# A reordered opening and a reworked routing tail in a fused attention and expert-choice kernel

### What does this kernel compute?

```python
# block 0
h = film(rmsnorm(x, norm1_w), cond, film1_w, film1_b)        # x * (1 + scale) + shift
Q, K, V = h @ q_w + q_b, h @ k_w + k_b, h @ v_w + v_b
attn = softmax(Q @ K.T * D ** -0.5)
x = x + (attn @ V @ proj_w + proj_b)
h = film(rmsnorm(x, norm2_w), cond, film2_w, film2_b)
x = x + gelu(h @ mlp_w1 + mlp_b1) @ mlp_w2 + mlp_b2
# block 1
shift = silu(t) @ W_ada.T + b_ada
h = layernorm(x, ln1_g, ln1_b) + shift
q, k, v = (h @ Wqkv.T)                                       # 16 heads of 64
q, k = layernorm(q, qn_g, qn_b), layernorm(k, kn_g, kn_b)
o = softmax(q @ k.T / sqrt(64)) @ v
x = x + o @ Wout.T
tok = x.reshape(1024, 128)
gate = softmax(tok @ Wgate.T)                                # 8 experts
vals, idx = top_k(gate.T, 128)                               # each expert takes 128 tokens
g = layernorm(tok[idx], mlp_g, mlp_b)
y = gelu(g @ fc1s.T + b1s) @ fc2s.T + b2s                    # per expert
tok = tok.at[idx].add(y * vals)
```

### Which lines change?

In the opening, Wqkv is loaded from SyncE's queue after the first weights and not from ScalarE's; of the constant parts of `k_low` and `q_shift` GpSimd sets one slot, and two DMAs copy it to the others; transposes of the identity that nothing reads (`keep_busy`) stand ahead of the first products; the low half of a weight bank is taken ahead of the softmax scaling; the last three banks of fused weights, wgate's transpose, the norms and one square change places; two low halves of k move from VectorE to GpSimd. In the tail, batch 0's turn and logits stand in the last unit, batch 1's are cut in halves and wait for single chunks, and `keep_busy` stands ahead of and in the digit search. The transposed one-hots are no longer transposed: TensorE multiplies the slot numbers, broadcast, with a bf16 identity (`slot_rows`), which lays a token's slot in every row, and VectorE (experts 0 to 3, `is_equal`) and ScalarE (experts 4 to 7, a square of the difference and a relu of one minus it) compare the rows with their own number. Cut to its core:

```diff
...
+            sp.dma_start(wqkv_raw[:, :, :], Wqkv.rearrange("(c p) d -> p c d", p=P)).then_inc(wqkv_in, 16)
...
+            sp.wait_ge(first_slot_set, 2)
+            for t in (k_low, q_shift):
+                flat = t[HD:P, :, :, :].bitcast(F32).rearrange("p s h n -> p s (h n)")
+                sp.dma_start(flat[:, 1:PAIRS, :], flat[:, 0:1, :].to_broadcast([P - HD, PAIRS - 1, 2 * N]))\
+                  .then_inc(tiles_ready, 16)
...
+            link(pool.tensor_copy(ident_bf[:, :], ident[:, :]))
+            link(pool.iota(slot_number[:, 0:1], [[1, 1]], base=0, channel_multiplier=1,
+                           allow_small_or_imprecise_dtypes=True))
+            pool.tensor_scalar(slot_number[:, 1:2], slot_number[:, 0:1], -1.0, None, ALU.mult)\
+                .then_inc(numbers_ready, 1)
...
-            link(pool.memset(k_low[HD:P, :, :, :].bitcast(F32), 0.0))
-            link(pool.memset(k_low[HD:HD + NC, :, :, :].bitcast(F32), 1.0))
-            link(pool.memset(q_shift[HD:P, :, :, :].bitcast(F32), 0.0))
-            pool.memset(v_s[:, :, :, D:D + 1], 1.0).then_inc(tiles_ready, 1)
-            norm_scale(1, 0, EPS0)
-            norm_scale(1, 1, EPS0)
+            link(pool.memset(k_low[HD:P, 0, :, :].bitcast(F32), 0.0))
+            link(pool.memset(v_s[:, :, :, D:D + 1], 1.0))
+            pool.memset(k_low[HD:HD + NC, 0, :, :].bitcast(F32), 1.0).then_inc(first_slot_set, 1)
+            pool.wait_ge(first_slot_set, 1)
+            pool.memset(q_shift[HD:P, 0, :, :].bitcast(F32), 0.0).then_inc(first_slot_set, 1)
+            pool.wait_ge(first_slot_set, 2)
             for b in range(B):
+                norm_scale(1, b, EPS0)
...
+            low_k(0)
             norm_scale(2, 1, EPS1)
+            low_k(1)
...
-            act.dma_start(wqkv_raw[:, :, :], Wqkv.rearrange("(c p) d -> p c d", p=P)).then_inc(wqkv_in, 16)
...
-            copy_weights(QK_BANKS + WOUT_BANKS + 1)
...
-            for n in range(QK_BANKS + WOUT_BANKS + 2, W_BANKS):
+            for n in range(QK_BANKS + WOUT_BANKS + 1, W_BANKS):
                 copy_weights(n)
-            act.wait_ge(wT_done, W_BANKS + 1)
-            act.activation(wgate_T[:, :], bank[6][:, 0:E], ACT.Copy).then_inc(wT_copied, 1)
             act.wait_ge(norm_in, 1)
             square(xn, 0)
             for n in range(HC, 2 * HC):
                 gelu0(n)
+            act.wait_ge(wT_done, W_BANKS + 1)
+            act.activation(wgate_T[:, :], bank[6][:, 0:E], ACT.Copy).then_inc(wT_copied, 1)
...
+                if isinstance(u, int) and u == UNITS:
+                    act.wait_ge(xaT_done, 1)
+                    act.activation(xa_T[:, 0:N], bank[6], ACT.Copy).then_inc(xaT_act, 1)
...
+            act.wait_ge(norm_in, 2)
+            square(xn, 1)
             q_high(0, 0)
             piece_affine(1)
-            act.wait_ge(norm_in, 2)
-            square(xn, 1)
...
-                for q in range(2):
-                    act.wait_ge(hotT_done, 2 * c + q + 1)
-                    act.activation(onehot_T[:, 4 * q:4 * q + 4, c * P:c * P + P],
-                                   bank[5 + q][:, :].rearrange("p (e n) -> p e n", e=4), ACT.Copy)\
-                       .then_inc(hotT_copied, 1)
+                far = tn_sq[:, c % 2 * NC:(c % 2 + 1) * NC, :].rearrange("p t d -> p (t d)")
+                act.wait_ge(rows_act, c + 1)
+                act.activation(far, bank[5 + c % 2][:, :], ACT.Square, bias=slot_number[:, 1:2]).then_inc(apart, 1)
+                act.wait_ge(apart, c + 1)
+                act.activation(onehot_T[:, 4:8, c * P:c * P + P], far.rearrange("p (e n) -> p e n", e=4), ACT.Relu,
+                               bias=1.0, scale=-1.0).then_inc(hotT_act, 1)
...
+                if 2 <= g <= QK_BANKS + 1:
+                    weights_low(g - 2)
                 if g:
                     k = g - 1
                     dve.wait_ge(exp0_done, k + 1)
                     link(dve.reciprocal(soft0[:, k, 2:3], soft0[:, k, 1:2]))
                     dve.tensor_scalar(p0[:, k % 2, :], p0[:, k % 2, :], soft0[:, k, 2:3], None, ALU.mult)\
                        .then_inc(p0_ready, 1)
-                if 2 <= g <= QK_BANKS + 1:
-                    weights_low(g - 2)
...
+            scaled(1, 0, x_mid)
             attended0(1)
-            scaled(1, 0, x_mid)
             batch_out0(1)
             weights_low(QK_BANKS + WOUT_BANKS)
             sum_squares(1, 1)
+            scaled(1, 1, x_mid)
             weights_low(QK_BANKS + WOUT_BANKS + 1)
-            scaled(1, 1, x_mid)
             into_h(1)
-            for n in range(QK_BANKS + WOUT_BANKS + 2, W_BANKS):
-                weights_low(n)
...
+            weights_low(QK_BANKS + WOUT_BANKS + 2)
             sum_squares(2, 0)
+            weights_low(QK_BANKS + WOUT_BANKS + 3)
             scaled(2, 0, xn)
...
+                    if isinstance(u, int) and u == UNITS - 1:
+                        last.then_inc(last_out, 1)
+                if not (isinstance(u, int) and u == UNITS - 1):
+                    last.then_inc(o_normed, 1)
...
-            low_here(0, HD, q_s).then_inc(lows_done, 1)
-            low_here(0, 0, k_low).then_inc(lows_done, 1)
+            low_here(0, HD, q_s).then_inc(q_low_done, 1)
             sum_squares(2, 1)
             piece_high(1, 1)
-            low_here(1, HD, q_s).then_inc(lows_done, 1)
+            low_here(1, HD, q_s).then_inc(q_low_done, 1)
             scaled(2, 1, xn)
-            low_here(1, 0, k_low).then_inc(lows_done, 1)
...
-            dve.wait_ge(xaT_done, 2)
-            dve.tensor_copy(xa_T[:, N:TOK], bank[6]).then_inc(xaT_dve, 1)
+            for half in range(2):
+                dve.wait_ge(xaT_done, 2 + half)
+                at = half * (N // 2)
+                dve.tensor_copy(xa_T[:, N + at:N + at + N // 2], bank[(6, 1)[half]][:, 0:N // 2]).then_inc(xaT_dve, 1)
...
+            dve.tensor_copy(slot_bf[:, :, :], slot_of[:, :, :]).then_inc(slots_ready, 1)
...
+            def turned_rows(c):
+                dve.wait_ge(rows_dve, c + 1)
+                dve.tensor_scalar(onehot_T[:, 0:4, c * P:c * P + P],
+                                  bank[3 + c % 2][:, :].rearrange("p (e n) -> p e n", e=4), slot_number[:, 0:1], None,
+                                  ALU.is_equal).then_inc(hotT_dve, 1)
+            dve.wait_ge(numbers_ready, 1)
+            for c in range(TC):
+                turned_rows(c)
+                if c == 2:
+                    copy_weights(0)
+                if c == 5:
+                    copy_weights(1)
...
+            def keep_busy(times, dst=bank[5]):
+                for _ in range(times):
+                    turn4(dst, [ident[:, :]] * 4)
             pe.wait_ge(consts, 1)
+            keep_busy(4)
             pe.wait_ge(early_in, 16 * len(early_loads))
             pe.transpose(bank[0][:, 0:EARLY], early_rows[:, :], ident[0:EARLY, 0:EARLY]).then_inc(cols_T, 1)
+            keep_busy(2)
...
+            keep_busy(1)
...
+            turn_norm(1, 0)
             proj0(1)
-            make_weights(QK_BANKS + WOUT_BANKS + 1)
...
+            make_weights(QK_BANKS + WOUT_BANKS + 1)
...
+                if isinstance(u, int) and u == UNITS:
+                    pe.wait_ge(o_normed, attended(0))
+                    turn4(bank[6], [x_att[:, c, :] for c in range(NC)]).then_inc(xaT_done, 1)
...
+                if isinstance(u, int) and u == UNITS:
+                    pe.wait_ge(xaT_act, 1)
+                    logits(0, NC)
...
-            def turn_tokens(b):
-                pe.wait_ge(o_normed, attended(b))
-                if b:
-                    pe.wait_ge(xaT_act, 1)
-                turn4(bank[6], [x_att[:, b * NC + c, :] for c in range(NC)]).then_inc(xaT_done, 1)
-            def logits(b):
-                pe.wait_ge((xaT_act, xaT_dve)[b], 1)
-                for c in range(b * NC, b * NC + NC):
-                    last = pe.matmul(bank[7][:, c * E:c * E + E], xa_T[:, c * P:c * P + P], wgate_T[:, :],
-                                     start=True, stop=True)
-                return last
-            turn_tokens(0)
-            logits(0)
-            turn_tokens(1)
-            logits(1).then_inc(logits_done, 1)
+            for half in range(2):
+                pe.wait_ge(xaT_act, 1)
+                for t in range(2):
+                    c = 2 * half + t
+                    pe.wait_ge(last_out, c + 1)
+                    last = pe.transpose(bank[(6, 1)[half]][:, t * P:t * P + P], x_att[:, NC + c, :], ident[:, :])
+                last.then_inc(xaT_done, 1)
+            for half in range(2):
+                pe.wait_ge(xaT_dve, half + 1)
+                last = logits(NC + 2 * half, 2)
+            last.then_inc(logits_done, 1)
+            keep_busy(4)
...
+                if n < DIGITS // 2:
+                    keep_busy(1)
...
+            def slot_rows(dst, c, q):
+                for e in range(4):
+                    last = pe.matmul(dst[:, e * P:e * P + P],
```

(145 more changed lines are left out.)

### What does the profiler show before the change?

How to read it: one execution, slowest core, us unless ns; L and a number is a source line. 1 busy time by engine, 2 the same in 40 slices (tenths; PEclk the granted TensorE clock), 3 DMA queues, 4 the chain that set the end, 5 groups by cost and what they waited for, 6 DMA issues and landing times.

```text
span 442.0 us, 8170 instructions
## 1 busy us (share of the span) xinstructions
PE 404.9 (92%) x2666; PEld 341.4 (77%) x2666; DVE 269.7 (61%) x641; ACT 283.8 (64%) x533; POOL 193.2 (44%) x192
## 2 busy tenths in 40 slices
PE   1989978799999999999999999999999896889994
PEld 1557656678888888888888888888887784778893
DVE  3566444876676667667667667666666537883333
ACT  2255627568777777777777877777776356666430
POOL 6810212445765675676566577567565001000000
PEclk9999999999999999999999999999999995699998
DMA  8400000076000000000000000000000000000001
GB/s 232 127 1 0 3 0 1 0 196 234 1 1 1 1 0 2 2 1 1 2 2 0 0 0 1 0 0 0 1 0 2 0 1 1 1 1 0 2 0 49
DMA packets 7504, 9.63 MB, mean 22 GB/s; under 512 B 371, under 2 KB 4270, under 8 KB 7470
## 3 DMA queue, kind: packets, MB, share of 16 engines
q1 hardware_dynamic: 5646, 7.11, 5.3%
q10 hardware_dynamic: 1824, 2.10, 1.6%
HBM read 8.68 MB, written 0.52 MB: 21 GB/s over the span
## 4 chain that ended last, share of the span: by engine, by line
PE 81%; DVE 10%; issue 2%; ACT 2%; POOL 2%; DMA 1%; SPq 0%; DVEq 0%; ACTq 0%; POOLq 0%
PE pair L1424 26%; PE pair L1376 10%; PE pair L1395 7%; PE bank L1409 6%; PE bank L1414 6%; PE pair L1189 6%; PE pair L1642 1%; DMA film<-in_L_cond_film_w_dram 1%; PE bank L1189 1%; PE pair L1548 1%; PE pair L1341 1%; PE pair L1265 1%; PE pair L1587 1%; PE bank L1587 1%; DVE xn L814 1%
## 5 line engine op out<-in xcount | busy, mean ns | idle before, releaser
L1424 PE MATMUL pair<-v_s,probs_T 128*128 128x129 f32 x1024 | 128.4, 275 | 0.6 <-ACT probs_T L667 0.6
L1424 PEld LDWEIGHTS pair<-v_s,probs_T 128*128 128x128 f32 x1024 | 124.6, 191 | 4.8 <-ACT probs_T L667 0.9
L976 DVE TENSOR_REDUCE negmax<-pair 128x1 f32<-128x512 f32 x128 | 88.2, 689 | 50.2 <-PE pair L1395 49.9
L667 ACT ACTIVATE probs_T<-bank 128x512 f32<-128x512 f32 x128 | 73.1, 596 | 48.9 <-PE bank L1414 39.6
L482 POOL TENSOR_TENSOR q_s<-kq,k_s 64x512 fp32r<-64x512 f32 x29 | 37.2, 1283 | 77.8 <-DVE k_s L964 77.8
L1395 PE MATMUL pair<-k_s,q_s 128*128 128x512 f32 x128 | 59.4, 464 | 2.8 <-DVE negmax L976 2.5
L472 POOL TENSOR_TENSOR qk_rstd<-qk_ms,minus_half 128x8 f32<-128x8 f32 x32 | 53.2, 1661 | 2.6 <-POOL qk_ms L468 0.2
L1409 PE MATMUL bank<-q_s,k_s 128*128 128x512 f32 x128 | 50.9, 398 | 0.2 <-ACT probs_T L667 0.2
L1414 PE MATMUL bank<-q_shift,k_low 128*128 128x512 f32 x128 | 50.5, 395 | 0.2 <-DVE q_shift L983 0.2
L998 DVE SCALAR_TENSOR_TENSOR x_att<-pair,o_rec,x_att 128x128 f32<-128x128 f32 x128 | 38.6, 345 | 1.1
L482 POOL TENSOR_TENSOR k_low<-kq,k_s 64x512 fp32r<-64x512 f32 x29 | 36.7, 1266 | 2.2
(11 more groups left out here) (281 smaller groups left out, 691.9 us busy)
## 6 DMA issues: line engine op xcount, KB each, us to landing
fc_raw<-in_L_cond_fc2s_dram SPq DMA_DIRECT2D x1, 2048.0 KB, 14.9
x_in<-in_x_dram ACTq DMA_DIRECT2D x1, 512.0 KB, 4.3
w<-in_L_cond_mlp_w_dram SPq DMA_DIRECT2D x2, 256.0 KB, 3.5
wout<-in_L_cond_Wout_dram SPq DMA_DIRECT2D x1, 512.0 KB
b_all<-in_L_cond_b2s_dram SPq DMA_DIRECT2D x1, 512.0 KB, 11.4
out_dram<-final SPq DMA_DIRECT2D x2, 256.0 KB, 3.5
film<-in_L_cond_film_w_dram SPq DMA_DIRECT2D x2, 128.0 KB, 5.2
wq<-in_L_cond_q_w_dram SPq DMA_DIRECT2D x1, 64.0 KB, 7.3
```

The costliest lines, as they stand in the source:

```text
L667: act.activation(probs_T[:, k % 2, :], bank[2 + k % 2][:, :], ACT.Exp).then_inc(exp_done, 1)
L976: dve.tensor_reduce(negmax[:, c:c + 1], bank[0][:, :], AX, ALU.max, negate=True).then_inc(max_done, 1)
L1424: last = pe.matmul(pair4[:, c // 2, c % 2 * (D + 1):(c % 2 + 1) * (D + 1)], probs_T[:, k % 2, c * P:c * P + P], v_s[:, r % (2 * PAIRS), k, :],
```

### How fast was the old version?

| what | value |
|---|---|
| median of 3 runs | 447.02 us (443.39 to 447.29) |
| the profiled execution | 443.76 us, its span 442.0 us |
| TensorE busy (matmul) | 404.9 us, 92% of the span |
| VectorE, ScalarE, GpSimd busy | 269.7, 283.8, 193.2 us |
| the chain that ended last | TensorE 81%, VectorE 10%, ScalarE, GpSimd and issue 2% each |

### Faster or slower?

Change in run time: -3.1%.

| | before | after |
|---|---|---|
| median | 446.39 us (443.39 to 447.29, 4 runs) | 431.82 us (431.06 to 432.77, 4 runs) |
| profiled execution, its span | 443.76 us, 442.0 us | 431.72 us, 430.0 us |
| mean granted clock of TensorE | 0.977 | 0.996 |

The ratio of after to before is 0.9686, with a 95% interval of 0.9635 to 0.9737: faster by 3.1%.

A forecast was written before the change was run, and what follows sets the result against it. The prediction took both ends to be bound by a chain handed from engine to engine, with the loop between unchanged. Opening 8 us plus tail 6 us gave 14 us off 447.02 us: 433 us, range 427 to 440 us.

The forecast's parts named there:

- the opening's 8 us: Opening up to about 100 us: earlier film weights, warm products, reordered weights and norms together save 8 us.
- the tail's 6 us: Routing tail and last attention unit: moved logits, bf16 slot products and a warm digit search together save 6 us.
- The forecast's way of ending slower: 250 us loop: added TensorE work lowers the clock to 0.92, loop 21 us longer, kernel 454 us; slower chance 0.03.
- Fused weights off the chain: Opening, before the first block's end: two fused-weight low halves of about 0.6 us each leave the chain.
- Low half ahead of the softmax scaling: Opening, block 0's attention: scaling and reciprocal leave the chain in some four steps, about 2 us.
- Film weights and warm first products: Opening: film weights landing earlier save about 2.3 us; dummy transposes warming TensorE save about 1.2 us over first products.
- Norms and the square moved: Opening: the reordered norms and the square add about 1.5 us of gain.
- Batch 0's logits in the last unit: Last attention unit: moving batch 0's logits, turn and copy there saves about 2 us, less 0.5 us for the copy.
- Compared rows: Tail, eight chunks: bf16 products replace one-hot transposes at half their time, about 3 us; ScalarE's two passes nearly bind.
- Warmth in the digit search: Tail, digit search at granted clock 0.50: keeping TensorE warm saves about 1.5 us.

### Why was the prediction right, and where its sum was not?

The time of 433 us was forecast and 431.8 us measured, and the direction and the opening's 8 us were right; the tail's 6 us were not.

**The main cause is the reordered opening.** With the opening changed alone and the old tail, the kernel took 434.0 us where the kernel before took 444.3 us beside it: 10.3 us. The traces of the kernel before and after show 8.0 us of it at block 0's output, and 7.9 us at the first unit's second score product, so the loop starts that much earlier and gives nothing back. All the changes of the tail together add 2.2 us, by the medians and from that product to the end in the traces. The forecast's way of ending slower, less clock in the 250 us loop, didn't come: the granted clock read 1.00 from 100 to 340 us in both traces.

**Fused weights off the chain: mis-sized, too low.** The forecast took off two low halves, about 1.2 us. Between the first batch's down-projection and its output stood the whole making of two banks, 1.10 us of products, 0.61 us of copy and two low halves of 0.59 and 0.68 us, and all 3.0 us left the chain. With only the last three banks and the gate weights' transpose put back, the stage from the down-projection to the first fused projection grew by 3.4 us, 3.2 us of it ahead of the output, and the kernel took 436.1 us. This is the largest single part of the gain.

**Low half ahead of the softmax scaling: right.** About 2 us were forecast, from some four steps in which the scaling leaves the chain. The traces give 2.25 us (28.23 us from block 0's first scores to its last mixing before, 25.98 us after), and with this order alone undone the stretch grew by 2.3 us beside a late transfer.

**Film weights and warm first products: too high.** The forecast had 2.3 us for the film weights' earlier landing and 1.2 us for dummy transposes that warm TensorE; both together gave 1.4 us in these two executions. The wait for the film weights went, but GpSimd's two norm scales, at 1.04 and 1.02 us behind its constants, became the limit, and between two batches TensorE idled 1.2 us; the first two q products took 1.71 us again, at the low clock, and only the k products gained, 1.44 to 0.88 us. The size is partly luck: in seven traces with the new opening block 0's first scores began between 16.5 and 19.4 us, against 19.2 us in the one trace of the kernel before, and only in the two that began at 16.5 us did the first q products take 0.86 us. And the tail costs the opening something: the bf16 identity and the slot numbers that it needs are set by GpSimd from 5.74 to 6.56 us, ahead of the first norm scale at 6.63 us, whose sum of squares was there at 6.08 us; some 0.5 us by an estimate from these rows.

**Norms and the square moved, 1.5 us: right in size, by one of the two.** The stretch from the last mixing to the first batch's down-projection, where the norm is now turned ahead of the second output projection, went from 9.8 to 8.4 us. That is read from the two traces and was not undone alone; the banks are not its cause, as it stayed at 8.4 us with them put back. The earlier square, in the stretch from the first fused projection to the first scores of the loop, gave nothing (15.8 us before, 15.9 us after): a low half of k, now on GpSimd, stood ahead of the norm scale that the square was hurried for, and VectorE's multiplication of `xn` behind it took 1.77 us instead of 0.69.

**Batch 0's logits in the last unit, 1.5 us: the step that failed most.** Moving them was taken as removing them. In the last unit TensorE must wait for ScalarE's copy, which stands behind its second exponential, and the products stand ahead of the unit's own mixing: the unit grew from 6.0 to 7.4 us, and the stretch behind it, from its last mixing to the maximum over the logits, shrank from 4.6 to 3.3 us. With the logits put back behind the unit the kernel took 431.7 us, the same.

**Compared rows, 3 us: mis-sized, 1.1 us.** The gather loop did become 4.9 us shorter (14.77 to 9.91 us). The price of the products was right as well: 0.24 us for four, where eight transposes took 0.87 us, so about half. But from the loop's end to the first scatter it took 8.70 us before and 12.49 us after. New on the chain are 1.2 us of slot rows for VectorE's half and a wait of 3.4 us for VectorE, into which of TensorE's own work only an up-projection and the last rows fit. VectorE's eight comparisons of 0.75 us stretch over 8.8 us, since two copies stand between them and VectorE waits 2.1 us for rows that TensorE makes behind other products. With the old transposes alone the stage behind the threshold was 1.1 us longer. The forecast looked for the limit at ScalarE inside the loop; it was VectorE and the order of the rows behind the loop.

**Warmth in the digit search, 1.5 us: nearly right, 1.0 to 1.3 us.** The search went from 22.40 to 21.08 us at a granted clock of 1.00 instead of 0.50; without the dummy transposes it took 22.04 us, and the kernel 432.5 us.

So the traces bear out 8.0 us in the opening and 2.2 us in the tail, where 8 and 6 were forecast. That 433 us still came so close is luck, for the reason lies outside the sum: most executions of the kernel before were slower than its profiled one (a median of 446.4 us beside 443.8 us), and in that one the output's store, which no term of the forecast touches, took 1.8 us longer than in any trace with the new opening. The 18 executions of the kernel before spread from 442.8 to 447.3 us; the four with the new opening and the old tail lie within 1.7 us. That points to the old opening as the source of the spread, but four are too few to show it, and its cause stays open.

Undone alone were the tail's three main parts, the banks and the low half. The rest of the opening (Wqkv's queue, the constants copied by DMA, the dummies there, the norm's turn, k's low halves on GpSimd) was not, so 2.8 of its 8.0 us are read from traces and not split by a run.

### What carries over to other kernels?

Put work that nothing needs soon behind the step that everybody waits for: the largest gain here came from two banks of weights that were made between a product and the result it was meant for. Work that is moved is only gained where its new neighbours wait for something else; look at what the engine would do in that gap, and at the in-order list of the engine that feeds it. When an operation goes to two other engines to relieve a third, add up the receiving engine's whole list up to the next wait, not its rate per step.

### What did the runs show of the hardware?

The same opening begins at different clocks. In three kernels with the same program up to there, block 0's first scores began at 16.29, 17.64 and 19.27 us. Matmuls of TensorE's timeline, first with the old transposes of one-hots, then with the three banks put back:

```profile
10.58 0.66 PE L1217 MATMUL bank<-ident,xn 128*128 128x128 f32 x4 [1.22 <-DVE xn L839]
11.07 1.02 PE L1273 MATMUL bank<-h_T,wq 128*128 128x512 f32 x2
```

```profile
10.59 1.11 PE L1232 MATMUL bank<-ident,xn 128*128 128x128 f32 x4 [1.22 <-DVE xn L842]
11.50 1.91 PE L1288 MATMUL bank<-h_T,wq 128*128 128x512 f32 x2
13.21 1.91 PE L1289 MATMUL pair<-h_T,wk 128*128 128x512 f32 x2
```

The work, the 1.22 us of idle time ahead of it and its start agree to 0.01 us, and the products take the time of 2.4 GHz in the one and of 1.2 GHz in the other: up to 3.0 us between two executions that no edit explains. The Trainium skill, on the page "TensorE: Matmul & The Clock Gate", section "What's actually happening", says that how many products run cold at a kernel's start varies from run to run; the trace agrees, with these starts. Nor is the granted clock of a stretch to be trusted that early: for 10 to 20 us the windows of the kernel before read 1.00, while two q products took 1.71 us.

VectorE and GpSimd slow each other. In the kernel after, timeline:

```profile
77.14 1.27 POOL L523 TENSOR_TENSOR k_low<-kq_second,k_s 64x512 fp32r<-64x512 f32 x1
77.20 1.76 DVE L841 TENSOR_TENSOR xn<-xn,rstd 128x512 f32<-128x512 f32 x1 [0.91 <-POOL rstd L453]
```

The same multiplication took 0.69 us in the kernel before, where VectorE made that low half itself. The other way round, GpSimd's `k_low` at 73.55 us, begun 0.10 us behind a two-input operation of VectorE, took 1.73 us instead of 1.27. The Trainium skill, on the page "SBUF — State Buffer", section "SBUF: two separate sides", says that an operation of VectorE with two SBUF inputs and one of GpSimd that reads SBUF lock each other out for a whole instruction; the trace agrees, with 1.07 us more on `xn`.

A large transfer can hold up the queue that issues it. With Wqkv on SyncE's queue, the next issue there (W_ada) took 6.04 us in the kernel after, and 6.12 to 7.20 us in the six other traces with it there, where it took 0.43 us before. The late rows were issued from 12.79 us on instead of 6.66; in one of the two executions whose first products ran fast, the one with 7.20 us, the chain then waited 0.66 us for them.
